# Three weight matrices summed item by item on chip, in place of four summed in DRAM

## The diff under test

There are three chains and three matrices. The scatter index puts each element where the item layout has it (item, partition, column), so that an item is one contiguous 512 KB block. `join_weights` is gone. Instead `raw` is loaded with an item of matrix 0, and GpSimd issues DMAs that add the same item of matrices 1 and 2 to it in on-chip memory, one matrix after the other, before the item is split. This is done for a pair of items at a time: for items 0 and 1 at the end of out0, for the other three pairs in the sparse product. Seven small VectorE operations that compute the index are added in the first stage.

```diff
-CHAINS = 4
+CHAINS = 3
...
-        w_rows = [w[0:D * D, :].rearrange("(r f) o -> r (f o)", f=D) for w in w_flat]
-        wg_s = w_rows[0].rearrange("(k p) (m f) -> m p k f", p=P, f=P)
+        w_items = [w[0:D * D, :].rearrange("(m p f) o -> m p (f o)", p=P, f=D) for w in w_flat]
...
+                    dve.tensor_scalar(src_tile_i, src_i, 7, None, ALU.logical_shift_right)
+                    link(dve.tensor_scalar(dst_tile_i, dst_i, 7, None, ALU.logical_shift_right))
+                    dve.tensor_copy(src_tile, src_tile_i)
+                    link(dve.tensor_copy(dst_tile, dst_tile_i))
                     dve.scalar_tensor_tensor(ed.w_key, dstf, float(D), srcf, ALU.mult, ALU.add)
+                    link(dve.tensor_tensor(src_tile, src_tile, dst_tile, ALU.subtract))
+                    link(dve.scalar_tensor_tensor(ed.w_key, src_tile, float(P * D - P), ed.w_key, ALU.mult, ALU.add))
                     link(dve.tensor_scalar(ed.inside, srcf, float(D), None, ALU.is_lt))
...
-                if len(source.shape) == 4:
-                    sp.dma_start(raw[:, q % 2, 0:size].rearrange("p (k f) -> p k f", f=P),
-                                 source.rearrange("a p k f -> (a p) k f")).then_inc(raw_in[q % 2], 16)
-                else:
-                    sp.dma_start(raw[:, q % 2, 0:size], source.rearrange("a p f -> (a p) f")).then_inc(raw_in[q % 2], 16)
+                sp.dma_start(raw[:, q % 2, 0:size], source.rearrange("a p f -> (a p) f")).then_inc(raw_in[q % 2], 16)
...
-                    if split_here:
+                    if split_here and not item_parts:
                         stream_split(pool, name, count, per, raw_in, split, used, lambda i, q: i * 4 + q + 1, 4,
                                      then=then, beside=None if beside is None else lambda n: beside(pool, n))
+                        return
+                    def complete(items, parts):
+                        for n in items:
+                            pool.wait_ge(raw_in[n % 2], 16 * (n // 2 + 1))
+                        for m, part in enumerate(parts):
+                            for n in items:
+                                if m:
+                                    pool.wait_ge(parts_in[n % 2], 16 * ((n // 2 - 1) * len(parts) + m))
+                                pool.dma_start(raw[:, n % 2, :], part[n % count], accum_op=ALU.add).then_inc(parts_in[n % 2], 16)
+                        for n in items:
+                            pool.wait_ge(parts_in[n % 2], 16 * (n // 2) * len(parts))
+                    def halve(n, free, rounded):
+                        pool.wait_ge(used, free)
+                        pool.tensor_copy(wh[:, n % SLOTS, :], raw[:, n % 2, :]).then_inc(pool_cast, 1)
+                        pool.wait_ge(pool_cast, rounded)
+                        pool.tensor_tensor(wl[:, n % SLOTS, :], raw[:, n % 2, :], wh[:, n % SLOTS, :].bitcast(F32),
+                                           ALU.subtract).then_inc(split, 1)
+                    pool.sem_inc(split, LEAD + 2)
+                    if split_here:
+                        for n in range(0, count, 2):
+                            for m in (n, n + 1):
+                                if n:
+                                    if m == n:
+                                        complete((n, n + 1), item_parts)
+                                    halve(m, m + 1, m - 1)
+                                beside(pool, m)
                     else:
-                        carried["next"] = 2
-                        pool.sem_inc(split, LEAD + 2)
                         beside(pool)
                         pool.wait_ge(split, count + LEAD)
-                        for q in range(2):
-                            pool.wait_ge(raw_in[q], 16 * (count // 2 + 1))
-                            pool.wait_ge(used, then[2][q])
-                            pool.tensor_copy(wh[:, q, :], raw[:, q, :]).then_inc(pool_cast, 1)
-                            pool.wait_ge(pool_cast, q + 1)
-                            pool.tensor_tensor(wl[:, q, :], raw[:, q, :], wh[:, q, :].bitcast(F32), ALU.subtract).then_inc(split, 1)
+                        for n in range(2):
+                            pool.wait_ge(raw_in[n], 16 * (count // 2 + 1))
+                        for m, part in enumerate(following_parts):
+                            for n in range(2):
+                                if m:
+                                    pool.wait_ge(parts_in[n], 16 * m)
+                                pool.dma_start(raw[:, n, :], part[n], accum_op=ALU.add).then_inc(parts_in[n], 16)
+                        for n in range(2):
+                            pool.wait_ge(parts_in[n], 16 * len(following_parts))
+                            halve(count + n, then[2][n], n + 1)
+                    carried["next"] = 0 if following is None else 2
...
-        def join_weights(pool):
+        def last_weights(pool):
             held["edges"].add_weights(pool, range(7 * W_LKV + W_LOUT, ET))
             for c in range(CHAINS):
                 pool.wait_ge(w_added[c], 16 * ((ET + CHAINS - 1 - c) // CHAINS))
-            joined = 0
-            for step in ([(0, 1), (2, 3)], [(0, 2)]) if CHAINS == 4 else ([(0, 1)], [(0, 2)]):
-                if joined:
-                    pool.wait_ge(w_joined, 16 * joined)
-                for to, of in step:
-                    pool.dma_start(w_rows[to], w_rows[of], accum_op=ALU.add, max_dma_last_dim=4096).then_inc(w_joined, 16)
-                    joined += 1
+            pool.sem_inc(w_all_added, 1)
...
-                    following=wg_s, late=(w_joined, 16 * (CHAINS - 1)), beside=join_weights, split_here=False)
+                    following=w_items[0], late=(w_all_added, 1), beside=last_weights, split_here=False, following_parts=w_items[1:])
             end_phase()
-            product("sparse", wg_s, 0, prep=FromRows("sparse_prep", xln_s, KT), sums=True, beside=counts_beside("sparse", 2))
+            product("sparse", w_items[0], 0, item_parts=w_items[1:], prep=FromRows("sparse_prep", xln_s, KT), sums=True, beside=counts_beside("sparse", 2))
             end_phase()
```

More of the change, by code:

```diff
@@ L153, in gps_kernel @@
         w_added, c_added = [lasting(f"weights_added{n}") for n in range(CHAINS)], lasting("counts_added")
-        w_joined = lasting("weight_matrices_joined")
+        w_all_added = lasting("all_weights_added")
         spare = {}
@@ L229, in prepare @@
             src_i, dst_i, high_i = (raw[0:EP, 0, 512 + ET * n:512 + ET * n + ET].bitcast(I32) for n in range(3))
-            srcf, dstf, lowf, highf = (tmp[0:EP, 3, ET * n:ET * n + ET] for n in range(4))
+            src_tile_i, dst_tile_i = (raw[0:EP, 1, 512 + ET * n:512 + ET * n + ET].bitcast(I32) for n in range(2))
+            srcf, dstf, lowf, highf, src_tile, dst_tile = (tmp[0:EP, 3, ET * n:ET * n + ET] for n in range(6))
             marks_high = tmp[0:EP, 0:3, :].rearrange("p a b -> p (a b)")[:, 0:ET * NDW // 2].bitcast(BF16)\
@@ L945, in product @@
         def product(name, items, bias, k_tiles=KT, per=ITEM, parts=1, load=None, prep=None,
-                    fetch=0, fetch_from=None, sums=False, following=None, late=None, store=None, beside=None, split_here=True):
+                    fetch=0, fetch_from=None, sums=False, following=None, late=None, store=None, beside=None, split_here=True, item_parts=(), following_parts=()):
             raw_in = [sem(f"{name}_raw{s}") for s in range(2)]
@@ L956, in product @@
             cast, pool_cast = sem(name + "_item_cast"), sem(name + "_item_rounded")
+            parts_in = [sem(f"{name}_item_parts{s}") for s in range(2)]
             x_pieces = [] if split_here else [sem(f"{name}_x_piece{n}") for n in range(KT)]
```

## The computation

```python
W = jnp.zeros((1024, 1024)).at[src, dst].add(edge_weight)   # edges outside 1024 x 1024 drop out
x = x + xn @ W.T + bias + attention(xn)                     # attention ends in "@ Wo + bo"
```

## Where the time went without the edit

| what | value |
|---|---|
| median of 3 runs | 2744.46 us |
| the profiled execution, its time | 2752.42 us |
| its span | 2750.6 us |
| PE busy | 2245.0 us (82%) |
| POOL busy | 1278.1 us (46%) |
| scatters into the weight matrices, x160 | 334.2 us, mean 2089 ns |
| the three DMAs of the join, median to landing | 23.6 us |
| loads of the eight weight items, median to landing | 4.8 us |
| longest wait of PE in the stages out0 and sparse | 75.0 us |

### One profiled run, no edit

How to read it: one execution, slowest core, us unless ns; L and a number is a source line. 1 busy time by engine, 2 the same in 40 slices (tenths; PEclk the granted TensorE clock), 3 DMA queues, 4 the chain that set the end, 5 groups by cost and what they waited for, 6 DMA issues and landing times. The chain is left out here.

```text
span 2750.6 us, 34042 instructions
## 1 busy us (share of the span) xinstructions
PE 2245.0 (82%) x12813; PEld 2023.8 (74%) x12813; DVE 1082.2 (39%) x1427; ACT 537.0 (20%) x878; POOL 1278.1 (46%) x727
## 2 busy tenths in 40 slices
PE   5799989685395364899988888988599985699997
PEld 4799978485394353899966666766399985698897
DVE  5777757520226784311144444344611213111111
ACT  1322223310101012100033333233300002122221
POOL 2488778330362046666588888865122300121111
PEclk7799999898696585999997979799799985799999
DMA  7355466788510011442367767654341228487963
GB/s 279 149 119 119 98 169 138 108 115 156 115 24 16 16 31 39 133 96 39 109 217 228 220 208 225 206 160 148 117 155 44 101 94 332 155 277 260 326 212 54
DMA packets 257164, 399.45 MB, mean 145 GB/s; under 512 B 145175, under 2 KB 177710, under 8 KB 250162
## 3 DMA queue, kind: packets, MB, share of 16 engines
q1 hardware_dynamic: 76626, 251.84, 26.3%
q0 software_dynamic: 148176, 58.56, 14.3%
q10 hardware_dynamic: 32272, 87.87, 10.4%
HBM read 247.96 MB, written 162.13 MB: 149 GB/s over the span
## 5 line engine op out<-in xcount | busy, mean ns | idle before, releaser
L75 PE MATMUL ps<-rh,wh 128*128 128x418 f32 x1344 | 493.1, 367 | 137.3 <-DVE rl L1126 110.7
L76 PE MATMUL ps<-rl,wh 128*128 128x418 f32 x1344 | 479.4, 357 | 0.0
L77 PE MATMUL ps<-rh,wl 128*128 128x418 f32 x1344 | 478.6, 356 | 0.0
L218 POOL DMA_INDIRECT cnt_flat<-edge_counts x160 | 326.3, 2040 | 229.6 <-DMA cnt_flat<-edge_counts 167.1
L210 POOL DMA_INDIRECT w_flat<-edge_weights x160 | 334.2, 2089 | 191.1 <-DMA w_flat<-edge_weights 97.2
L75 PE MATMUL ps<-wh,rh 128*128 128x256 f32 x1280 | 364.4, 285 | 32.5 <-POOL rl L553 20.8
L75 PEld LDWEIGHTS ps<-rh,wh 128*128 128x128 f32 x1344 | 258.4, 192 | 151.1 <-issue 114.8
L76 PE MATMUL ps<-wl,rh 128*128 128x256 f32 x1280 | 363.2, 284 | 0.0
L77 PE MATMUL ps<-wh,rl 128*128 128x256 f32 x1280 | 363.0, 284 | 0.0
L75 PEld LDWEIGHTS ps<-wh,rh 128*128 128x128 f32 x1280 | 244.2, 191 | 33.7 <-issue 21.2
L76 PEld LDWEIGHTS ps<-rl,wh 128*128 128x128 f32 x1344 | 259.4, 193 | 8.7 <-issue 5.3
(11 more groups left out here) (304 smaller groups left out, 3632.0 us busy)
## 6 DMA issues: line engine op xcount, KB each, us to landing
raw<-moe SPq DMA_DIRECT2D x64, 512.0 KB, 5.2
moe_hi<-wh SPq DMA_DIRECT2D x64, 512.0 KB, 2.6
moe_lo<-wl SPq DMA_DIRECT2D x64, 512.0 KB, 4.1
expert_high<-moe_hi SPq DMA_DIRECT2D x16, 1376.0 KB, 16.0
expert_low<-moe_lo SPq DMA_DIRECT2D x16, 1376.0 KB, 20.0
w_flat<-wl POOLq DMA_DIRECT2D x4, 4096.0 KB, 39.3
w_flat<-w_flat POOLq DMA_DIRECT2D x3, 4096.0 KB, 23.6
expert_high<-moe_hi SPq DMA_DIRECT2D x8, 1536.0 KB, 25.3
```

Source lines behind the costliest of these rows:

```text
L75: pe.matmul(out, lh, rh, start=first, stop=False)
L76: pe.matmul(out, lh, rl, start=False, stop=False)
L77: return pe.matmul(out, ll, rh, start=False, stop=last)
L218: pool.indirect_dma_start(out=cnt_flat[:, :], out_offset=bass.IndirectOffsetOnAxis(ap=self.c_index[:, t:t + 1], axis=0), in_=self.count[:, ...
```

## Forecast, written ahead of the run

TensorE was taken to bound the kernel as a whole, the chain through GpSimd the stretch between out0 and the sparse product. Terms: -50 + 12 + 3 + 18 = -17 us, so 2727 us, 8 times in 10 between 2702 and 2754 us.

## Measured

Change in run time: +1.5%.

The changed kernel took 2788.57 us (median of 4 runs, 2780.62 to 2794.64) against 2745.0 us before (4 runs, 2733.55 to 2753.83). The ratio is 1.0152, with a 95% interval of 1.011 to 1.0194: slower by 43.6 us. The profiled execution took 2791.94 us, its span is 2790.2 us.

What follows compares the result with a forecast made beforehand.

Steps and rivals of the forecast that it cites:

- the term for the later scatters: Scatters up to the last landing: time given back with three in flight, 12 us for the last ones, 3 us before.
- The 3 us: Stages before out0: smaller delays of the scatters with three in flight, 3 us given back.
- The 12 us: End of out0: last 14 scatters about 1.8 us more each beside heavy loads while the traffic lasts, 12 us given back.
- the head: From last scatter's landing to first split: 71.4 us of join and loads replaced by 21 us, gain 50 us.
- the price in the sparse product: Sparse product: with on-chip adding GpSimd needs 36 us per pair against TensorE's 27.2 us, so TensorE waits 18 us.
- The rival: Head and sparse product: adding on GpSimd's queue takes 16 us per round, giving 2791 us; slower by over 0.5%: 0.14.

## Looking back

### Why the prediction was wrong, step by step

The kernel became slower (2788.57 us against 2745.0 us, 43.6 us more) where 17 us of gain were forecast. The main cause is that three chains in place of four make the run of 160 scatters longer: its last scatter landed at 739.57 us, where the traces of three kernels with four chains have 650.21, 663.63 and 676.66 us, 63 to 89 us earlier. It is shown from both sides. With three chains alone, everything else as before, the kernel took 2805.27 us against 2745.08 us, 60 us more, although its join in DRAM is 20 us shorter. With the change kept but four chains, it took 2738.77 us, faster than before by 0.4% (ratio 0.9956, 0.9918 to 0.9994).

- **The step that failed** was the term for the later scatters, which the forecast put at 12 us for the last scatters and 3 us for all earlier ones. In the traces of before and after it is 89 us. Of it 31 us arise in out0, where 12 were forecast, and 58 us in the two stages before, where 3 were forecast: 40 us in the key/value product and 18 us in the query product.
- **The 3 us.** The prediction gave no working for them. The trace before had the warning: TensorE already waited 6.25 us for GpSimd at the end of the key/value product, so GpSimd had no slack there. A scatter is issued every 2.28 us, so three issues cover 6.8 us, and the median landing over the whole run of scatters is 6.9 us: with three in flight many come too late. After the change GpSimd's waits for its own scatters in that stage rose from 6.9 us in 8 to 56.4 us in 23; its wait for VectorE to make the weights fell from 34.7 us to 26.6 us, and TensorE waited 45.04 us.
- **The 12 us.** The prediction took the late landings for an effect of the loads beside out0, counted 14 scatters at 1.8 us more each, which is 25 us, and took about half of that, "while the traffic lasts". Measured were 31 us. The traces show late landings from the 132nd scatter on, already in the query product: with three chains alone, 4.1 to 5.3 us for the ten scatters before it and 15.5 to 19.3 us for the eight after it, while all DMAs together moved less (53 and then 28 GB/s). These are the scatters whose edges lie outside the matrix and go to 125 spare cells.
- **Right: the head.** Removing the join in DRAM was forecast to give 50 us. From the last landing to the first split 71.4 us became 18.1 us, 53 us.
- **Right in size, in part by luck: the price in the sparse product.** Forecast were 18 us, all of them TensorE waiting, from a cycle of 36 us per pair of items. The cycle was 35.1 us, with two rounds of adding in 15.3 us (16 forecast), and the price 20.7 us. But TensorE waited only 12.9 us for the split items; about 8 us more went into the same matmuls, 120.48 us busy against 112.48, as the mean granted clock over the product was 0.89 against 0.96. The forecast had no such term.
- **The rival was the wrong one.** The prediction's strongest way to a slower kernel was slow on-chip adding, 2791 us. The time came out near that, 2788.57 us, but a round of adding took 7.6 us, where 8 us were forecast and 16 us by the rival. No rival priced slower scatters. A right number for a wrong reason is no support.
- **Sum by measured terms:** 89.4 - 53.3 + 20.7 = 56.8 us in the pair of profiles, where the forecast had 15 - 50 + 18 = -17. The medians differ by 43.6 us; the last landing varies by 26 us between the profiled executions of three kernels with four chains.

What stays open is how the loss splits. Counted with the 20 us by which their join is shorter, three chains joined in DRAM cost 80 us on one chip and 79 us on another. With the four matrices kept and only the number in flight held to three, the loss was 56 us on the latter chip and 28 us on yet another. So the number in flight makes a part, which the traces place in the two earlier stages (26 to 32 us and 8 to 14 us longer). Another part goes with there being three matrices. With a fourth matrix that was allocated and zeroed but not used, three chains took 2759.74 us in place of 2786.57 us on the same chip, 27 us less; so the place of tensors in DRAM or the zeroing may have a share, and neither was tested by itself. Out0 was no shorter with it (147.6 us; three matrices took 147 to 162 us there, four took 125 to 140 us whether three or four scatters were in flight). One idea, not tried, is that with three matrices each region of 125 spare cells is hit again sooner.

### What to carry to other kernels

In a kernel like this the number of chains of a read-modify-write is the number in flight. Compare its cover (chains times issue interval) with the slow landings and not with the median. Here 6.8 us of cover against landings of 3.5 to 12.5 us made one stage 40 us longer. Ask this in every stage in which the chain runs, and look who ends each stage: an engine without slack at a barrier passes its stalls on to the end. Look also at what the slow transfers write, and not only at what runs beside them. When a change bundles a saving with a cheaper-looking resource cut, cost the cut over the resource's whole life, here some 500 us of scatters, and not only beside the saving.

### What the runs showed of the hardware

A scatter of 125 single values moves only 500 bytes. Counted from the start of the issuing instruction, which itself takes 1.98 us, it landed after 3.5 to 12.5 us (median 6.5) beside the key/value product of the changed kernel, and after 17.1 to 27.3 us (median 22.1, of the five landings that the trace holds) in out0 of the kernel before. The Trainium skill, DMA: Bandwidth & Descriptors, section Anatomy of one DMA, puts the fixed cost of a DMA issued by GpSimd at about 2.0 us, most of it the wait until the last byte is confirmed in the target memory. The shortest landing here, 3.5 us for an adding scatter, is 1.5 us above that; the median of 6.5 us and the 22 us in out0 are far above it, and for planning chains the measured ones decide.

What a scatter writes to goes with its landing time. In each trace that holds these landings they jump at the 132nd scatter of 160, where the edges begin to lie outside the matrix and to go to the same 125 cells: with three chains alone from 4.1 to 5.3 us to 15.5 to 19.3 us. All DMAs together moved less after the jump (28 GB/s) than before it (53 GB/s), and a packet of the scatters took about 60 ns in place of 18 ns (an estimate from the queue's packets and their share of the engines). A plain DMA of 627 KB beside them landed after 3.3 us before the jump, and two after it after 17.5 us (median). No run changed the cells alone.

Adding from DRAM into on-chip memory is quick: the second of two rounds of 1 MB for a pair of items took 8.5 us from its first issue to the split (789.44 to 797.96). And two schemes that keep three scatters in flight did not cost the same when one had four matrices and the other three (28 and 56 us on two chips, against 80 and 79 us with the shorter join counted in), which was not expected and is not explained.
